# The last steps of a graph layer interleaved with the first blocks of a 30-step loop

## What was changed

The layer's steps 0 to 4 stand ahead of slot 0, and steps 5 to 8 stand behind slots 0 to 3, on all four engines, TensorE among them. The neighbour products alternate between banks 0 to 3 and 4 to 7. VectorE takes groups 0 and 1 in halves of two tiles. POOL makes the shift of the first normalisation in two operations, which VectorE made in one. The additions of the output bias to the residual on POOL (BIAS_AT) stand one slot later, and the blocks whose squares or silu values are added in pairs are one earlier or later in the pattern of 14. The clearing of the column sums (psS) moves from slot 0 to slot 2.

```diff
-        ZB = 4
         ps = ctx.enter_context(nc.psum_tensor("ps", [128, 8, 512], F32))
...
         psB = ps[:, 3:8, :]
-        psN = ps[:, 4:8, :]
         psZ = ps[:, 0:4, :]
...
         LEAD = 2
+        FIRST_STEPS = 5
+        HALF = (0, 1)
+        BANK = (0, 4, 0, 4, 0, 4, 4)
         NA = 5
-        BIAS_AT = (2, 3, 4, 5, K_LAST - 5, K_LAST - 3, K_LAST - 1)
+        BIAS_AT = (3, 4, 5, 6, K_LAST - 5, K_LAST - 3, K_LAST - 1)
         LASTG = (REST - 1) // GT
...
             if layer_step:
-                for i in range(NG):
-                    layer_step(i)
+                for g in range(FIRST_STEPS):
+                    layer_step(g)
             for q in range(NG + 1):
                 slot(q, q)
-                if layer_step and q < LEAD:
-                    layer_step(NG + q)
+                if layer_step and FIRST_STEPS + q < NG + LEAD:
+                    layer_step(FIRST_STEPS + q)
             with eng.Fori(0, (STEPS - 2) // 2) as it:
...
-            return i % UNROLL in (0, 2, 4, 6, 8, 10, 12)
+            return i % UNROLL in (1, 3, 5, 7, 9, 11, 13)
...
-            return i % UNROLL in (3, 7, 11)
+            return i % UNROLL in (2, 6, 10)
+        def halves(g):
+            return [(0, 2), (2, GT)] if g in HALF else [(0, GT)]
+        def neigh_bank(t):
+            return BANK[t // GT] + t % GT
...
                     nc.gpsimd.tensor_tensor(rstd[:, rows_of(n)], var[:, rows_of(n)], mhalf[0:P, :], ALU.pow).then_inc(s_rstd1, 1)
+                    pool.wait_ge(s_rstd1, 2 * n + 1)
+                    nc.gpsimd.tensor_tensor(sd[:, rows_of(n)], mv[:, rows_of(n), 0], rstd[:, rows_of(n)], ALU.mult).then_inc(s_rstd1, 1)
+                    pool.wait_ge(s_rstd1, 2 * n + 2)
+                    nc.gpsimd.tensor_scalar(shift[:, rows_of(n)], sd[:, rows_of(n)], -1.0, None, ALU.mult).then_inc(s_shift, 1)
...
                     wait_block(act, s_hi, q, NG + 1)
+                    if isinstance(q, int) and q == 1:
+                        act.wait_ge(s_np, NT)
                 first = isinstance(q, int) and q - 1 < NG
...
                     wait_block(act, s_sqp, q, 3)
+                    if isinstance(q, int) and q == 2:
+                        act.wait_ge(s_gsum, NT)
                     nc.scalar.activation(psQ, sT[:, (i - 1) % NG, 1, :], ACT.Square)
...
-            def weight_sums(g):
-                rows = rows_of(g)
-                dve.wait_ge(s_np, (g + 1) * GT)
-                nc.vector.tensor_scalar(wsum[:, rows], psN[0:P, :, C], EPS_WSUM, None, ALU.max).then_inc(s_rw, 1)
-                dve.wait_ge(s_rw, 2 * g + 1)
-                nc.vector.reciprocal(wsum[:, rows], wsum[:, rows]).then_inc(s_rw, 1)
-                dve.wait_ge(s_rw, 2 * g + 2)
             def layer_sum(g):
-                for t in range(g * GT, (g + 1) * GT):
-                    nc.vector.scalar_tensor_tensor(out=y_sb[:, t, :], in0=psN[0:P, t % ZB, 0:C], scalar=wsum[:, t:t + 1],
-                                                   in1=y_sb[:, t, :], op0=ALU.mult, op1=ALU.add).then_inc(s_gsum, 1)
+                for a, b in halves(g):
+                    n = 2 * (g + sum(1 for other in HALF if other < g) + (a > 0))
+                    rows = slice(g * GT + a, g * GT + b)
+                    dve.wait_ge(s_np, g * GT + b)
+                    nc.vector.tensor_scalar(wsum[:, rows], ps[0:P, BANK[g] + a:BANK[g] + b, C], EPS_WSUM, None, ALU.max).then_inc(s_rw, 1)
+                    dve.wait_ge(s_rw, n + 1)
+                    nc.vector.reciprocal(wsum[:, rows], wsum[:, rows]).then_inc(s_rw, 1)
+                    dve.wait_ge(s_rw, n + 2)
+                    for t in range(g * GT + a, g * GT + b):
+                        nc.vector.scalar_tensor_tensor(out=y_sb[:, t, :], in0=ps[0:P, neigh_bank(t), 0:C], scalar=wsum[:, t:t + 1],
+                                                       in1=y_sb[:, t, :], op0=ALU.mult, op1=ALU.add).then_inc(s_gsum, 1)
...
-            def first_shift(g):
-                dve.wait_ge(s_rstd1, g + 1)
-                nc.vector.scalar_tensor_tensor(out=shift[:, rows_of(g)], in0=mv[:, rows_of(g), 0], scalar=-1.0,
-                                               in1=rstd[:, rows_of(g)], op0=ALU.mult, op1=ALU.mult).then_inc(s_shift, 1)
             dve.wait_ge(s_selfe, NT + 2)
...
                 if g < NG:
-                    weight_sums(g)
                     layer_sum(g)
-                if g >= LEAD:
-                    first_shift(g - LEAD)
                 if 1 <= g <= NG:
...
             def slot(q, i):
-                if isinstance(q, int) and q == 0:
+                if isinstance(q, int) and q == 2:
                     nc.vector.memset(psS, 0.0).then_inc(s_sums0, 1)
...
             num_tile = numT[:, :, 0:NT * P].rearrange("p k (n t) -> p k t n", t=NT)
-            for t in range(NT):
-                if t >= ZB:
-                    pe.wait_ge(s_gsum, t - ZB + 1)
-                for k in range(KC):
-                    mm = nc.tensor.matmul(psN[0:P, t % ZB, 0:C + 1], num_tile[:, k, t, :], neighT[:, k, :],
-                                          start=(k == 0), stop=(k == KC - 1))
-                mm.then_inc(s_np, 1)
-            pe.wait_ge(s_gsum, NT)
+            def neigh_products(g):
+                for t in range(g * GT, (g + 1) * GT):
+                    if g >= 2:
+                        pe.wait_ge(s_gsum, t - (GT if g == NG - 1 else 2 * GT) + 1)
+                    for k in range(KC):
+                        mm = nc.tensor.matmul(ps[0:P, neigh_bank(t), 0:C + 1], num_tile[:, k, t, :], neighT[:, k, :],
+                                              start=(k == 0), stop=(k == KC - 1))
+                    mm.then_inc(s_np, 1)
+            def layer_step(g):
+                if g < FIRST_STEPS:
+                    neigh_products(g)
+                if g == FIRST_STEPS - 1:
+                    neigh_products(NG - 2)
+                if g == NG - 1:
+                    neigh_products(NG - 1)
...
                     pe.wait_ge(s_first, q + 1)
+                    if q < 2:
+                        pe.wait_ge(s_gsum, FIRST_STEPS * GT)
                 for j in range(GT):
...
             pe.wait_ge(s_w16, 2)
-            ffn_slots(slot, pe)
+            ffn_slots(slot, pe, layer_step)
```

## The program it belongs to

```python
def _L0_gnn_ref(x, edge_index, edge_weight, W_self, W_neigh, bias):
    row, col = (edge_index[0], edge_index[1])
    weighted = x[row] * edge_weight[:, None]
    num = jax.ops.segment_sum(weighted, col, num_segments=N)
    wsum = jax.ops.segment_sum(edge_weight, col, num_segments=N)
    wsum = jnp.maximum(wsum, EPS_WSUM)
    neigh = num / wsum[:, None]
    out = x @ W_self.T + neigh @ W_neigh.T + bias
    nrm = jnp.maximum(jnp.linalg.norm(out, axis=-1, keepdims=True), EPS_NORM)
    return out / nrm
...
    def step(h, _):
        h = h + 0.01 * jnp.tanh(h)
        h = h * jax.nn.sigmoid(h)
        h = _layernorm(h, ln_w, ln_b)
        h = jnp.einsum('bsc,dc->bsd', h, W) + b
        return (h, None)
    x, _ = jax.lax.scan(step, x, None, length=N_ITERS)
...
x = x + _L0_gnn_ref(_layernorm(x, axis=-1), edge_index, edge_weight, L0_gnn_W_self, L0_gnn_W_neigh, L0_gnn_bias)
x = x + _L0_ffn_ref(_layernorm(x, axis=-1)[None], L0_ffn_ln_w, L0_ffn_ln_b, L0_ffn_W, L0_ffn_b)[0]
```

## Where the time went without the edit

| What | us |
|---|---|
| median of the timed runs | 1390.27 |
| the profiled execution's own time | 1389.26 |
| its span in the trace | 1387.4 |
| busy: TensorE matmul / VectorE / ScalarE / POOL | 1201.6 / 1009.2 / 774.3 / 1150.7 |
| the first product of the layer's last steps starts | 526.82 |
| the first split-weight product of slot 7 starts | 598.15 |

### One profiled run, no edit

One profiled execution on the slowest core, in us unless ns is written; L12 is line 12 of the kernel. 1 busy time (PEld: TensorE's weight loads), 2 busy tenths in 40 slices (PEclk: granted clock), 3 DMA queues, 4 the chain that ended last, 5 costly groups with the idle time before them and its releaser, 6 DMA issues.

```text
span 1387.4 us, 33310 instructions
## 1 busy us (share of the span) xinstructions
PE 1201.6 (87%) x10912; PEld 865.6 (62%) x10913; DVE 1009.2 (73%) x1937; ACT 774.3 (56%) x1533; POOL 1150.7 (83%) x1336
## 2 busy tenths in 40 slices
PE   0788787878788787589999999999999999999997
PEld 0777776777777677455555555555555555555556
DVE  8443333333333336789999999999999999999986
ACT  4100000000000003879989989989999999999982
POOL 4777777777777773599999999999999999999996
PEclk9655555555555559799999999999999999999999
DMA  8333333333333330000000000000000000000003
GB/s 242 105 107 107 104 106 107 104 106 107 105 106 107 104 106 12 1 2 2 0 0 0 0 0 0 0 0 0 0 0 0 0 0 0 0 0 0 0 1 94
DMA packets 24244, 63.64 MB, mean 46 GB/s; under 512 B 7561, under 2 KB 9268, under 8 KB 24150
## 3 DMA queue, kind: packets, MB, share of 16 engines
q0 software_dynamic: 18816, 51.41, 12.9%
q1 hardware_dynamic: 4894, 10.72, 2.6%
q10 hardware_dynamic: 442, 0.65, 0.2%
HBM read 56.33 MB, written 6.41 MB: 45 GB/s over the span
## 4 chain that ended last, share of the span: by engine, by line
PE 48%; POOL 25%; issue 14%; ACT 5%; DVE 4%; DMA 1%; DVEq 1%; POOLq 1%; ACTq 0%
PE ps L953 26%; POOL gath L374 19%; PE ps L825 8%; PE ps L994 7%; PE ps L880 5%; ACT numT L505 4%; POOL rstep L414 3%; PE ps L894 1%; PE ps L969 1%; DMA x_sb<-in_x_dram 1%; DVE y_sb L723 1%; POOL vstep L411 1%; DVE x_sb L730 1%; POOL vstep L409 1%; DMA gath<-ln_scratch,idx 1%
## 5 line engine op out<-in xcount | busy, mean ns | idle before, releaser
L374 POOL DMA_INDIRECT gath<-ln_scratch,idx x392 | 371.9, 949 | 125.9 <-issue 120.1
L880 PE MATMUL ps<-onehot,gath 128*128 128x64 f32 x1568 | 338.3, 401 | 94.6 <-DVE onehot L663 64.0
L880 PEld LDWEIGHTS ps<-onehot,gath 128*128 128x128 f32 x1568 | 329.0, 313 | 114.2 <-DVE onehot L663 76.5
L419 POOL TENSOR_TENSOR gath<-work,iota_f 128x896 f16<-128x896 f32 x210 | 398.3, 1897 | 0.7 <-DVE iota_f L793 0.7
L953 PE MATMUL ps<-iota_f,w 128*128 128x448 f16 x1624 | 374.3, 353 | 0.0
L495 ACT ACTIVATE gath<-ps,bcol 128x448 f32<-128x448 f32 x406 | 254.8, 628 | 78.2 <-PE ps L953 77.9
L470 ACT COPY lnT<-ps 128x224 f32<-128x224 f32 x28 | 9.7, 346 | 455.8 <-PE ps L825 455.8
L505 ACT ACTIVATE numT<-gath,bcol 128x448 f32<-128x448 f32 x406 | 246.7, 657 | 0.0
L953 PEld LDWEIGHTS ps<-iota_f,w 128*128 128x128 f16 x1624 | 159.1, 98 | 114.0 <-issue 0.7
L782 DVE TENSOR_TENSOR work<-numT,ps 128x896 f32<-128x896 f32 x210 | 225.0, 1072 | 6.1 <-PE ps L825 6.1
L414 POOL TENSOR_TENSOR rstep<-vstep,mhalf 128x4 f32<-128x4 f32 x210 | 212.3, 1011 | 17.5 <-POOL vstep L411 2.2
(11 more groups left out here) (124 smaller groups left out, 1098.7 us busy)
## 6 DMA issues: line engine op xcount, KB each, us to landing
gath<-ln_scratch,idx POOLq DMA_INDIRECT x392, 2.7
ln_scratch<-work SPq DMA_DIRECT2D x7, 448.0 KB, 6.3
x_sb<-in_x_dram SPq DMA_DIRECT2D x7, 384.0 KB, 7.8
out_dram<-x_sb SPq DMA_DIRECT2D x7, 384.0 KB
x_sb<-in_x_dram ACTq DMA_DIRECT2D x7, 60.0 KB, 8.0
out_dram<-x_sb SPq DMA_DIRECT2D x7, 60.0 KB
w_raw<-in_L_gnn_W_self_dram SPq DMA_DIRECT2D x1, 256.0 KB, 11.5
w_raw<-in_L_gnn_W_neigh_dram SPq DMA_DIRECT2D x1, 256.0 KB, 11.7
```

What stands on the lines that cost most here:

```text
L374: nc.gpsimd.indirect_dma_start(out=gath[:, r, :], out_offset=None, in_=ln1_dram[:, :], in_offset=bass.IndirectOffsetOnAxis(ap=idx[:, r:r + ...
L419: nc.gpsimd.tensor_tensor(loT[:, g, :, :], hnT[:, g, :, :], hiT[:, g, :, :], ALU.subtract).then_inc(s_lo, 1)
L880: mm = nc.tensor.matmul(psB[:, j % 2, c * W:(c + 1) * W], rows, onehot[:, j % 2, h, :], start=(h == 0), stop=(h == 1))
```

## Timing with the edit

The kernel needs nearly the same time, 0.29% less.

The changed kernel took 1386.66 us, the median of 8 runs (1385.45 to 1387.45), against 1390.40 us for the kernel before, measured beside it (8 runs, 1390.03 to 1391.34). The ratio is 0.9971, with a 95% interval of 0.9960 to 0.9982: 3.7 us less. The profiled execution of the changed kernel took 1387.45 us, the longest of its eight, with a span of 1385.6 us; the profiled execution of before took 1389.26 us, less than any of its timed runs. The two traces' spans thus differ by only 1.8 us and hide part of the gain.

What follows compares the result with a forecast made beforehand. Three limits in turn: VectorE waiting for products, VectorE nearly always busy to the last variance, then in-order POOL. About 3 us gained ahead of the loop should reach the end: 1387.0 us, range 1383.0 to 1390.2.

Steps and rivals of the forecast that it cites:

- The loop's work per block is the same, so about 3 us should reach the end: In the block loop: unchanged work per block, so about 3 us gained ahead of it lasts to the kernel's end.
- Start: about 2 us from halves and eight banks: At the start, VectorE waits 3.62 and 2.75 us for products of groups 0 and 1; about 2 us comes back.
- Last variance at 576.4 us, later than before, by the work put ahead of it: On VectorE: interleaving puts about 6 us more work ahead, moving the last variance from 572.88 to about 576.4 us.
- POOL as the limit behind it: After the last variance: POOL, in order, readies the fourth factor at 592.9 us, 4.1 us earlier; 1.8 us remains at the next.
- About 3 us from the stretch ahead of the loop: Early blocks: 1.8 us left at the fifth factor, plus a pair addition moved ahead, gives about 3 us from there on.
- The way to no gain: Between interleaved steps: VectorE also waits for tanh, last variance 3 us later than worked out, time 1390 us; same: 0.36.

## Afterwards

### Why the prediction was right on the time, and where it was not

The forecast was 1387.0 us, about 3 us less, all of it from the stretch ahead of the loop; 1386.66 us was measured, 3.7 us less. The main cause lies ahead of the loop, and has two parts that were not told apart. With halves of groups and eight banks VectorE had its first variance 11.79 us after the first neighbour product in place of 14.02 us, both with TensorE's clock at 1.00: 2.2 us. And the interleaving of the layer's last steps with the first blocks lets that reach the loop: with it undone and all else kept, the kernel took 1388.58 us against 1386.49 us, and VectorE's sum in slot 14 (where block 14 starts, early in the loop) came 101.0 us after the first product, against 98.5 to 99.1 us with it and 101.9 to 102.1 us before the change (estimates for a clock of 1.00, from traces with up to 6.0 us at 0.50). How much of this the order alone is worth is open, as undoing it also brings a wait of 1.37 us for banks that groups 5 and 6 share.

The second cause is the shifted pattern of pair additions: alone it took 1388.87 us against 1391.20 (2.1 us by the ratio), and the loop's 13 passes from slot 14 to slot 196 took 676.5 us in place of 677.8 us, as in the changed kernel.

- **"The loop's work per block is the same, so about 3 us should reach the end."** This step failed. The work is the same, but a pass became 0.10 us shorter (677.82 to 676.50 us over 13 passes), since the pattern decides which slot's factor waits behind a pair addition on POOL: TensorE's longest such wait went from 0.53 to 0.45 us in each pass. That a change of order in a loop body is paid 14 times over was not weighed at all.
- **Start: about 2 us from halves and eight banks.** Right, at like clock: 2.2 us at 1.00. The traces taken as they are hide it. The forecast read the products' speed from one trace of before that ran at 1.00; in the first trace of the changed kernel TensorE spent 5.4 us at 0.50, and each microsecond of that cost about 0.48 us, so its first variance came after 14.33 us.
- **Last variance at 576.4 us, later than before, by the work put ahead of it.** The mechanism was right: from the first variance to the last it took 5.2 us more (31.87 to 37.09 us), for about 6 us less some tenths in the forecast. 578.4 us was measured, as the start was late by the clock. With the clock at 1.00 (in the run with the bias additions one slot earlier) it was done 49.7 us after the first product, as the forecast had it (576.4 less 526.82, 49.6 us).
- **POOL as the limit behind it.** Right in kind: POOL's factor for the fourth block's normalisation came 2.4 us earlier than before (4.1 forecast) and that for the fifth 0.0 us (1.8 forecast); the missing 1.7 to 1.8 us are about the 2.0 us by which the last variance was late. Moving the bias additions one slot earlier brought the fifth factor 2.3 us nearer to the last variance, and slot 14 by 1.0 to 1.7 us.
- **About 3 us from the stretch ahead of the loop.** Right, as far as an estimate goes: 2.8 to 3.6 us at like clock. The two first traces, taken as they are, show only 0.2 us there (101.89 and 101.70 us), since the one of before ran at 1.00 and the one after started at 0.50.
- **The way to no gain,** VectorE waiting for tanh between the interleaved steps, cost two waits of 0.29 us and no more.

That 1387.0 us lies so near to 1386.66 us is in part luck. The sum left out 1.3 us in the loop and 0.3 to 0.5 us at the end; with them the traces at like clock give 4.4 to 5.4 us. The first set of runs gave 3.7 us (2.5 to 5.6 by its interval), and the second 4.7 us between the medians (1391.20 and 1386.49). What the clock was at the first products in the timed runs is not on record.

What stays open, besides the share of the order: with the pattern of before put back into the changed kernel the trace's loop was only 0.7 to 0.8 us longer, not 1.3, and loop and end together 1.2 to 1.3 us, but the time (1385.73 us, ratio 0.9963 to the kernel before) showed no loss; the first product's start scatters by 2 us between traces. And two kernels with the same three waits per pass, the one before and the one that isn't interleaved with the old pattern, differ by 0.04 us a pass (677.82 and 677.32 us over 13 passes), for which no row was found.

### What to carry to other kernels

Where one stage drains while the next fills, ask which in-order engine is idle during the drain and late during the fill (here POOL, idle for 8.3 us and then late), and start the next stage's first blocks inside the drain; count what is put ahead of the drain's own last operation. Look at the order of a loop body as something that is paid in every pass, even where the work is the same. Before two traces are compared, read the granted clock in the stretch that matters in both, how long it was low as well as where it began, and cut the time at marks of the kernel, not at the start of the span. When one part of a change is undone to see its worth, look for what the other parts had tuned to it: here the banks of group 6 fitted the interleaved order alone, and the run without it paid 1.37 us for them.

### What the runs showed of the hardware

TensorE met the same products, after the same code, at a clock of 1.00 in three traces, in one of which it fell to 0.50 about 0.4 us later, and at 0.50 in five, where it stayed for 4.6 to 6.0 us more. With the same halves and banks VectorE's first wait was 1.89 us at the one and 3.44 us at the other, and the first variance came 11.8 against 14.0 to 14.6 us after the first product, 0.47 to 0.48 us for each microsecond at 0.50. The Trainium skill, page "TensorE: Matmul & The Clock Gate", section "What's actually happening", warns that one kernel's count of slow matmuls differs from run to run; these traces agree. The clock can fall again near the end: in the trace after, the 12 matmuls of slot 209 took 3.96 us in the chain of waits, and the clock was 0.60 between 1354 and 1358 us, after TensorE had waited for a pair addition and a factor (busy for 1.13 of the 4 us before). In the second trace of the same kernel it stayed at 1.00 there.
